# Own values and keys in two passes over the contraction, the last values step behind two output tiles, and the first norm without lag

## What was changed

It acts in three places. At the start, the own values and keys are computed in two passes of eight chunks each: values of chunks 0 to 7, keys of chunks 0 to 7, values of 8 to 15, keys of 8 to 15; the loads come in that order, with the key slabs in halves. The results of the first pass go to the f32 buffers `pv` and `pk`, and VectorE adds the second pass to them. The halo's eight products then run side by side, four chunks at a time. At the end of attention, the last values step comes behind the first two tiles of output block 2, ahead of tile 7 of block 1. In the first norm, every tile's scale factors follow its own statistics, `y1b` has eight buffers (two pairs share a place), the last tile is normalized in halves by ScalarE and VectorE and transposed in halves; the stores of tiles 0 and 1 are cut into blocks, and the load `gu(1, 0)` comes behind the last transpose. Semaphore counts are adapted throughout.

```diff
...
+    pv = [at(f"pv{i}", 512, F32, (160 + 2 * i) * KB) for i in range(8)]
+    pk = [at(f"pk{i}", 512, F32, (104 + 2 * i) * KB) for i in range(8)]
...
-    y1b = [at(f"y1b{i}", D, F16, (112 + 4 * i) * KB) for i in range(2)]
+    y1b = [at(f"y1b{i}", D, F16, (112, 116, 40, 44, 112, 116, 48, 52)[i] * KB) for i in range(8)]
...
+        def wpos(b, j):
+            if (b, j) == (0, 7):
+                return 9
+            if b == 1 and j < 2:
+                return 7 + j
+            return 8 * b + j
...
-                if b % 2 == 0:
-                    t.wait_ge(ve_p, 4 * r + b // 2 + 1)
+                if r == 2 or r == 3:
...
+            for q in range(2):
+                for k in range(8 * q, 8 * q + 8):
+                    t.wait_ge(ld_xv[k], 32)
+                    for j in range(8):
+                        if q == 1 and k == 8:
+                            free(j, 1)
+                        mm = t.matmul(bank(j), xo[:, T * k + 128 * j:T * k + 128 * j + 128],
+                                      wv[:, 512 * k:512 * k + 512], start=(k == 8 * q), stop=(k == 8 * q + 7))
+                        if k == 8 * q + 7:
+                            mm.then_inc(pe_p, 1)
+                for g in range(HKV):
+                    t.wait_ge(ld_wk[q][min(g, 2)], 16 if g < 2 else 32)
+                    for tt in range(2):
+                        free(2 * g + tt, 2 * q)
+                        for k in range(8 * q, 8 * q + 8):
+                            mm = t.matmul(bank(2 * g + tt), wk[:, 2048 * g + 128 * k:2048 * g + 128 * k + 128],
+                                          xo[:, T * k + 512 * tt:T * k + 512 * tt + 512],
+                                          start=(k == 8 * q), stop=(k == 8 * q + 7))
+                        mm.then_inc(pe_p, 1)
+            for c in range(4):
+                t.wait_ge(ld_halo[c // 2], 32)
                 for j in range(8):
-                    mm = t.matmul(bank(j), xo[:, T * k + 128 * j:T * k + 128 * j + 128],
-                                  wv[:, 512 * k:512 * k + 512], start=(k == 0), stop=(k == KC - 1))
-                    if k == KC - 1:
+                    if c == 0:
+                        free(j, 3)
+                    for k in range(4 * c, 4 * c + 4):
+                        xk = xh[:, HALO * k:HALO * k + HALO]
+                        if j < 4:
+                            mm = t.matmul(bank(j), xk[:, 128 * j:128 * j + 128], wv[:, 512 * k:512 * k + 512],
+                                          start=(k == 0), stop=(k == KC - 1))
+                        else:
+                            mm = t.matmul(bank(j), wk[:, 2048 * (j - 4) + 128 * k:2048 * (j - 4) + 128 * k + 128], xk,
+                                          start=(k == 0), stop=(k == KC - 1))
...
+            def wo_tile(b, j):
+                if j == 0 or (b, j) == (1, 2):
+                    t.wait_ge(ld_wo[b % 2], (64, 128, 128)[b - 1])
+                if b > 1:
+                    t.wait_ge(ve_wo, wpos(b - 1, j) + 1)
+                elif j < 4:
+                    t.wait_ge(ac_exp, NIT)
+                elif j < 6:
+                    t.wait_ge(ve_wo, wpos(0, j + 2) + 1)
+                else:
+                    t.wait_ge(ve_pv, 25 + j)
+                for h in range(HQ):
+                    mm = t.matmul(bank(j), attn[:, T * h + 128 * j:T * h + 128 * j + 128],
+                                  wo[b % 2][:, 512 * h:512 * h + 512], start=(h == 0), stop=(h == HQ - 1))
+                mm.then_inc(pe_wo, 1)
...
+                if n == NIT + 12:
+                    wo_tile(1, 0)
+                    wo_tile(1, 1)
+                    values(NIT // 4 - 1)
...
-                v.wait_ge(pe_p, 8 + 2 * g + 1)
...
+                v.tensor_copy(pk[j][:, :], bank(j)).then_inc(ve_p, 1)
+            for j in range(8):
+                v.wait_ge(pe_p, 16 + j + 1)
+                if j % 2 == 0:
+                    v.wait_ge(ve_p, j // 2 + 1)
+                else:
+                    v.wait_ge(ac_p, j // 2 + 1)
+                v.tensor_tensor(vT[:, 512 * (4 + j):512 * (4 + j) + 512], pv[j][:, :], bank(j),
+                                ALU.add).then_inc(ve_p, 1)
+            for j in range(8):
+                v.wait_ge(pe_p, 24 + j + 1)
+                if j % 2 == 0:
+                    v.wait_ge(ve_p, 4 + j // 2 + 1)
+                else:
+                    v.wait_ge(ac_p, 4 + j // 2 + 1)
+                a = TK * (j // 2) + HALO + 512 * (j % 2)
+                v.tensor_tensor(kT[:, a:a + 512], pk[j][:, :], bank(j), ALU.add).then_inc(ve_p, 1)
...
+            add_wo(1, 0)
+            add_wo(1, 1)
+            attn_out(NIT // 4 - 1)
+            add_wo(0, NQT - 1)
...
-            for n in range(NQT + 1):
-                if n < NQT:
-                    v.wait_ge(ld_xr[2][n // 4], 64)
-                    v.wait_ge(pe_wo, 24 + n + 1)
-                    sl = Sx[n][:, 1536:2048]
-                    v.tensor_tensor(sl, sl, bank(n), ALU.add).then_inc(ve_wo, 1)
-                    v.wait_ge(ve_wo, 24 + n + 1)
-                    v.bn_stats(bst[n][:, 18:24], sl).then_inc(ve_bn, 1)
-                    v.wait_ge(ve_bn, 24 + n + 1)
-                    v.bn_aggr(mv[n][:, :], bst[n][:, :]).then_inc(ve_ag, 1)
-                    v.wait_ge(ve_ag, n + 1)
-                    v.tensor_scalar(sd[n][:, :], mv[n][:, 1:2], EPS, None, ALU.add).then_inc(ve_ep, 1)
-                if 1 <= n < NQT + 1:
-                    m = n - 1
-                    v.wait_ge(ac_sd, m + 1)
-                    v.reciprocal(rs1[m][:, :], sd[m][:, :]).then_inc(ve_rs, 1)
-                    v.wait_ge(ve_rs, m + 1)
-                    v.scalar_tensor_tensor(nm1[m][:, :], mv[m][:, 0:1], -1.0, rs1[m][:, :], ALU.mult,
-                                           ALU.mult).then_inc(ve_nm, 1)
+            v.memset(eps[:, :], EPS).then_inc(ve_eps, 1)
+            for n in range(NQT):
+                v.wait_ge(ld_xr[2][n // 4], 64)
+                v.wait_ge(pe_wo, 24 + n + 1)
+                sl = Sx[n][:, 1536:2048]
+                v.tensor_tensor(sl, sl, bank(n), ALU.add).then_inc(ve_wo, 1)
+                v.wait_ge(ve_wo, 24 + n + 1)
+                v.bn_stats(bst[n][:, 18:24], sl).then_inc(ve_bn, 1)
+                v.wait_ge(ve_bn, 24 + n + 1)
+                v.bn_aggr(mv[n][:, :], bst[n][:, :]).then_inc(ve_ag, 1)
+                v.wait_ge(ac_sd, n + 1)
+                v.reciprocal(rs1[n][:, :], sd[n][:, :]).then_inc(ve_rs, 1)
+                v.wait_ge(ve_rs, n + 1)
+                v.scalar_tensor_tensor(nm1[n][:, :], mv[n][:, 0:1], -1.0, rs1[n][:, :], ALU.mult,
+                                       ALU.mult).then_inc(ve_nm, 1)
+            v.wait_ge(ve_nm, NQT)
+            v.wait_ge(pe_wo, 32)
+            v.tensor_scalar(y1b[NQT - 1][:, 1024:2048], Sx[NQT - 1][:, 1024:2048], rs1[NQT - 1][:, :], nm1[NQT - 1][:, :],
+                            ALU.mult, ALU.add).then_inc(ve_y7, 1)
...
+            for b in range(3):
+                for j in range(2):
+                    s.wait_ge(ve_wo, wpos(b, j) + 1)
+                    spill_block(j, b)
...
-                    m = n - 1
-                    s.wait_ge(ve_nm, m + 1)
-                    if m >= 2:
-                        s.wait_ge(ld_tr[m - 2], 16)
-                    s.activation(y1b[m % 2][:, :], Sx[m][:, :], AF.Identity, bias=nm1[m][:, :],
-                                 scale=rs1[m][:, :]).then_inc(ac_y1, 1)
+            s.wait_ge(ve_eps, 1)
+            for n in range(NQT):
+                s.wait_ge(ve_ag, n + 1)
+                s.activation(sd[n][:, :], mv[n][:, 1:2], AF.Sqrt, bias=eps[:, :]).then_inc(ac_sd, 1)
+                if n < 2:
+                    spill_block(n, 3)
+                s.wait_ge(ve_nm, n + 1)
+                if n in (4, 5):
+                    s.wait_ge(ld_tr[n - 4], 16)
+                if n >= 6:
+                    s.wait_ge(pe_wo, 32)
+                e = D if n < NQT - 1 else 1024
+                s.activation(y1b[n][:, 0:e], Sx[n][:, 0:e], AF.Identity, bias=nm1[n][:, :],
+                             scale=rs1[n][:, :]).then_inc(ac_y1, 1)
             s.wait_ge(ld_scl, 32)
...
-            for k in range(KC):
-                g.dma_start(wv[:, 512 * k:512 * k + 512], wv_ks[k, :, :]).then_inc(ld_xv[k], 16)
-                g.dma_start(xo[:, T * k:T * k + T], x_own[k, :, :]).then_inc(ld_xv[k], 16)
-            for i in range(HKV):
-                g.dma_start(wk[:, 2048 * i:2048 * i + 2048], wk_os[i, :, :]).then_inc(ld_wk[i], 16)
+            for q in range(2):
+                for k in range(8 * q, 8 * q + 8):
+                    g.dma_start(wv[:, 512 * k:512 * k + 512], wv_ks[k, :, :]).then_inc(ld_xv[k], 16)
+                    g.dma_start(xo[:, T * k:T * k + T], x_own[k, :, :]).then_inc(ld_xv[k], 16)
+                for i in range(HKV):
+                    a = 1024 * q
+                    g.dma_start(wk[:, 2048 * i + a:2048 * i + a + 1024],
```

(184 more changed lines are left out.)

3 lines of the change are left out of this document (1 added, 2 removed).

## The computation

```python
q = (x @ Wq).reshape(B, S, 16, 128).transpose(0, 2, 1, 3)      # x: (2, 4096, 2048)
k = (x @ Wk).reshape(B, S, 4, 128).transpose(0, 2, 1, 3)       # repeated for 4 heads each
v = (x @ Wv).reshape(B, S, 4, 128).transpose(0, 2, 1, 3)
scores = jnp.einsum('bhnqd,bhnkd->bhnqk', qb, kb) / 128        # window of 512 keys
attn = jnp.einsum('bhnqk,bhnkd->bhnqd', softmax(where(valid, scores, neg)), vb)
x = layernorm(x + attn @ Wo)
Wg, Wu, Wd = [(w - 128.0) * scale[:, None] for w, scale in ...]  # 2048 -> 8192 -> 2048
x = layernorm(x + (silu(x @ Wg.T) * (x @ Wu.T)) @ Wd.T)
```

## The kernel as it stood

| | before |
| --- | --- |
| time, median of 3 | 1673.16 us (1673.02 to 1675.7) |
| the profiled execution's own time | 1671.09 us |
| its span on the slowest core (core 1) | 1669.5 us |
| spans of the eight cores | 1663.0 to 1669.5 us |
| TensorE (PE) busy | 1628.3 us, 98% of the span |
| VectorE (DVE) busy | 941.7 us, 56% |
| ScalarE (ACT) busy | 444.4 us, 27% |
| GpSimd (POOL) busy | 303.9 us, 18% |
| chain that ended last | PE 94%, DMA 3%, POOL 1%, DVE 1%, issue 1% |

### Its profile

The page is one execution under the profiler, slowest core; times in us unless marked ns, Lnnn a source line. Parts: engine busy times, 40 slices in busy tenths (PEclk is TensorE's granted clock), DMA queues, the critical chain, the costliest instruction groups (busy, mean ns, idle before and its releaser), DMA issues.

```text
span 1669.5 us, 24042 instructions; the slowest of 8 cores (1663.0 to 1669.5 us)
## 1 busy us (share of the span) xinstructions
PE 1628.3 (98%) x7644; PEld 740.9 (44%) x7644; DVE 941.7 (56%) x1592; ACT 444.4 (27%) x629; POOL 303.9 (18%) x459
## 2 busy tenths in 40 slices
PE   6999999999799999999999999999999999999997
PEld 2444444444344444444444444444444444444443
DVE  0116666645678777777803331787777777344555
ACT  0116665402342333233210111223332332000022
POOL 6015555611000100101000000001001011011143
PEclk9999999999899999999999999999999999999999
DMA  9969999987877654444558678654444445897122
GB/s 148 176 107 139 145 149 162 161 165 175 140 139 137 129 112 91 90 88 77 100 117 176 132 145 158 131 101 77 86 92 89 89 76 104 173 221 134 26 87 115
DMA packets 161497, 206.96 MB, mean 124 GB/s; under 512 B 109536, under 2 KB 111712, under 8 KB 160224
## 3 DMA queue, kind: packets, MB, share of 16 engines
q0 software_dynamic: 40576, 136.33, 47.3%
q1 hardware_dynamic: 119504, 60.45, 17.3%
q10 hardware_dynamic: 1296, 8.65, 1.3%
HBM read 282.98 MB, written 25.17 MB: 185 GB/s over the span
## 4 chain that ended last, share of the span: by engine, by line
PE 94%; DMA 3%; POOL 1%; DVE 1%; issue 1%; ACT 0%; SPq 0%; DVEq 0%; ACTq 0%; POOLq 0%
PE ps L362 46%; PE ps L432 22%; PE ps L308 6%; PE ps L459 5%; PE ps L344 5%; PE ps L296 2%; DMA wk<-wk_os 2%; PE ps L233 2%; PE ps L278 1%; PE ps L280 1%; PE ps L325 1%; PE ps L285 1%; PE ps L255 1%; PE ps L247 1%; PE ps L241 1%; DMA yC<-y1b 1%
## 5 line engine op out<-in xcount | busy, mean ns | idle before, releaser
L432 PE MATMUL ps<-wd,ht 128*128 128x512 bf16 x1664 | 359.5, 379 | 0.7 <-DVE wd L522 0.7
L432 PEld LDWEIGHTS ps<-wd,ht 128*128 128x128 bf16 x1664 | 162.7, 98 | 197.3 <-issue 1.5
L362 PE MATMUL ps<-yT,cmb 128*128 128x512 f16 x1024 | 228.9, 382 | 11.7 <-DVE yT L615 11.7
L362 PE MATMUL ps<-yA,raw 128*128 128x512 f16 x1024 | 226.2, 379 | 0.0
L362 PE MATMUL ps<-yC,cmb 128*128 128x512 f16 x1024 | 226.2, 379 | 0.0
L362 PEld LDWEIGHTS ps<-yT,cmb 128*128 128x128 f16 x1024 | 100.7, 98 | 134.8 <-issue 15.7
L1046 POOL DMA_DIRECT2D raw<-wg_is x64 | 34.4, 537 | 682.5 <-PE ps L362 599.4
L362 PEld LDWEIGHTS ps<-yA,raw 128*128 128x128 f16 x1024 | 100.2, 98 | 120.8
L362 PEld LDWEIGHTS ps<-yC,cmb 128*128 128x128 f16 x1024 | 100.2, 98 | 120.8
L547 DVE TENSOR_REDUCE mins<-ps 128x1 f32<-128x640 f32 x128 | 105.3, 822 | 79.3 <-PE ps L285 79.2
L915 ACT ACTIVATE raw<-raw 128x2048 f16<-128x2048 f16 x64 | 121.8, 1904 | 49.0 <-DMA raw<-wg_is 47.7
(11 more groups left out here) (117 smaller groups left out, 1728.8 us busy)
## 6 DMA issues: line engine op xcount, KB each, us to landing
raw<-wg_is POOLq DMA_DIRECT2D x64, 512.0 KB, 6.8
raw<-wu_is POOLq DMA_DIRECT2D x64, 512.0 KB, 8.8
wd<-wd_bs POOLq DMA_DIRECT2D x52, 512.0 KB, 8.3
wq<-wq_os POOLq DMA_DIRECT2D x16, 512.0 KB, 34.1
wo<-wo_bs POOLq DMA_DIRECT2D x16, 512.0 KB, 7.3
Sx<-x_res POOLq DMA_DIRECT2D x32, 256.0 KB, 6.8
y1s<-Sx ACTq DMA_DIRECT2D x8, 1024.0 KB, 4.6
ybk<-y1s SPq DMA_DIRECT2D x32, 256.0 KB, 11.2
```

What stands on the lines that cost most here:

```text
L362: mm = t.matmul(bank((14 * p + x) % 8), w[:, 128 * k:128 * k + 128], y[:, 512 * k:512 * k + 512], start=(k == 0), stop=(k == 7))
L432: mm = t.matmul(bank(j), hcols((4 * s + c) % HALF, 128 * j, 128), wd[w % 4][:, 512 * c:512 * c + 512], start=(n == 0 and c == 0), stop=(n ...
```

## Timing with the edit

Change in run time: -0.59%.

The changed kernel takes 1664.71 us (median of 3, 1662.8 to 1665.6), against 1673.16 before. The ratio to the kernel before is 0.9941, with a 95% interval of 0.9924 to 0.9958: 9.9 us less (7.0 to 12.7); the two medians lie 8.5 us apart, within that interval. It is faster, by about half of the 20 us forecast, and the time lies above the range.

A forecast was written before the change was run, and what follows sets the result against it. TensorE bounds the kernel, so only its idle stretches can be won: 7.7 (start) + 2.5 (last values) + 8.3 + 1.5 (first norm) = 20.0 us, giving 1653 us, between 1648 and 1660.

The forecast's parts named there:

- Start: forecast 7.7 us: Own values and keys at the start: two passes fill TensorE's loading time, keys end at 69.1 instead of 76.7, 7.7 us won.
- later loads stay ahead: At the start, after the first half slab at 27.4, loads precede need: chunk 15 at 52.4 with 72 matmuls behind it.
- Last values step: forecast 2.5 us: End of attention: two output tiles fill TensorE's 2.5 us wait at the last values, winning 2.5 us.
- the way to end slower: Queue limits everywhere: slower half slabs and late output block 3 weights could lose 20 us and more, 1677 us; slower, chance 0.03.
- First norm: forecast 8.3 + 1.5 us: First norm: free buffer and halved last tile start the fifth product at 439.9, not 448.2, 8.3 us; clock gives 1.5.
- where 1.5 us were counted: First norm: the 32 matmuls after the wait took 9.73 against 7.07 us; a shorter wait gives back 1.5 of 2.7.

## Looking back

### Why the prediction was wrong

**The main cause of the measured time.** The change makes the kernel faster (ratio 0.9941, 9.9 us; in the profiled execution the mean span of the eight cores fell by 7.5 us) because it shortens two of TensorE's waits: the first scores come 4.5 us earlier and the stretch from the last output tile to the last gate and up product is 6.4 us shorter, on the mean of the eight cores. It is not 20 us faster above all because the stretch between, from the last scores to the last output tile, got 4.4 us longer (102.2 to 106.6) where 2.5 us were forecast to be won. There TensorE now waits 3.65 us for the weights of output block 4, and the granted clock falls behind that wait on seven cores. Two parts of the change make these weights late, and the forecast's sum priced neither: the new order leaves 6.7 us less between their release and their need, and the stores of tiles 0 and 1, moved into this stretch by blocks, slow the load queue. With these stores alone put back to the norm the stretch took 103.0 us and the kernel 1661.05; with the order of the last values step put back as well, 101.3. With the order alone put back it still took 107.1, since then the last values step waits. With stores and order as changed, but two loads moved behind block 4's weights, it took 101.1 and the kernel 1660.26.

**Start: forecast 7.7 us, measured 4.5.** That the second pass fills the loading time is right: the keys end at 71.9 us on the mean and not at 76.7. The step that failed is "later loads stay ahead". It priced every load at 2.5 us a chunk and counted only TensorE's matmuls from the first half slab on, to end at 69.1. On the mean of the cores the keys begin 0.7 us later than forecast (28.1 us, not 27.4); from there TensorE waits 1.2 us for second halves of key slabs, 0.2 for own tokens and 0.4 for VectorE, which holds the PSUM banks, and its work takes 42.1 us and not 41.7. The chain that ended last of the changed kernel on core 4 (start us, us, what) shows nearly unbroken work:

```profile
29.17 13.97 PE ps L253 x64
43.15 13.81 PE ps L244 x64
56.96 7.01 PE ps L253 x32
64.13 0.70 DVE kT L582
65.01 7.07 PE ps L253 x32
72.12 3.61 PE ps L265 x16
```

but the keys begin at 29.2 there, and VectorE's copies and sums hold the PSUM banks for 1.2 and 1.1 us. On core 1 it is the loads: TensorE's waits there between 27 and 118 us are

```profile
PE ps L253 <- DMA wk<-wk_os: 3.4, 2, 3.1
PE ps L253 <- DVE vT L573: 1.2, 1, 1.2
```

The last two half slabs, forecast for 59 us, come at 68.0. The masks are fetched at that time by another queue; with that fetch behind the halo the waits for second halves fell from 1.2 to 0.2 us on the mean, and the first scores came at 112.1 us and not 113.4.

**Last values step: forecast 2.5 us, measured a loss.** The two tiles do fill the wait: it is gone on all eight cores. But the 2.5 us were the profiled core's wait, the longest of the eight; the mean was 1.0. And the forecast named the price of the order, output weights "ordered two tiles later", as the way to end slower, but for block 3, and took it to need a slower queue everywhere. It is block 4 that waits, 3.65 us on the mean, since its weights are last in a row of loads that is released when the last tile of block 1 is done: on one core 47.8 us were left from release to need instead of 54.5, of which the row had needed at most 48.6. With two of the gate and up loads moved behind these weights the stretch took 101.1 us.

**The moved stores: not in the sum at all.** The change cuts the stores of tiles 0 and 1 into blocks and issues them as soon as a block is added; the forecast does not mention it. By single profiled executions they cost 3.6 us with the new order and 5.8 with the old, where two kernels alike in this stretch differed by 1.9. In the new order part of it is the wait for block 4's weights; in the old it is the last values step, which waits 3.6 us on the mean instead of 1.0 before the change, while the last of the transposes that it needs lands 9.6 us after its issue (6.1 with the stores put back too, 7.3 before, each on the mean of the cores). The Trainium skill's page "DMA: Bandwidth & Descriptors", section "Issuing engines are not separate DMA queues", says that transfers started by different engines run on the same 16 DMA engines and interleave. The traces agree: beside 0.52 MB of stores and 0.82 MB of another queue, the load queue moved 7.04 MB in 45 us on one core instead of 7.57; with the stores alone put back, 7.55 on the mean of the cores, against 7.14 with them and 7.72 before the change.

**First norm: forecast 8.3 + 1.5 us, measured 6.4.** The mechanism was right; the sizes were off. The wait of the fifth product fell to 4.2 us on every core, where 3.4 was expected. Timeline of the changed kernel on core 1 (start us, us, instruction, idle before):

```profile
427.31 7.07 PE L395 MATMUL ps<-yA,raw 128*128 128x512 f16 x32
...
430.53 1.24 ACT L1000 ACTIVATE y1b<-Sx,nm,rs 128x1024 f16<-128x1024 f32 x1 [0.68 <-DVE nm L655]
...
438.59 8.75 PE L395 MATMUL ps<-yT,cmb 128*128 128x512 f16 x32 [4.20 <-DVE yT L678]
```

Before, the last normalization began 7.3 us after its factors were ready, for want of a buffer; now it follows them at once and ends at 431.8, but from there to the product takes 6.8 us and not 6.2. Then the 11.7 us that the forecast started from were again the largest of eight (9.6 to 11.7, mean 10.45), so 6.25 us were won. And the clock gave back little where 1.5 us were counted: the 32 matmuls behind the wait, 7.07 us at the full clock, took 8.75 on core 1 and not 9.73, but 9.02 on the mean of the cores and not 9.20.

What stays open: why the load queue's rate differs from core to core, and what the constants' load, which the new order also brings into the stretch of block 4's weights, costs by itself; no run put it back alone.

### What to carry to other kernels

Read a wait on all cores before it is priced: the profiled core is the slowest one, and each of its two waits priced here (11.7 and 2.5 us) was the longest of the eight, against means of 10.45 and 1.0. For each load that is in time, note how long it is released ahead of its need and what stands before it in its queue; an order of work that brings the need closer spends that lead, here 6.7 of 54.5 us, when about 5.9 were to spare. A store brought forward into an idle engine's time is not free when the DMA engines are full there.

### What the runs showed of the hardware

The granted clock made most of the waits for block 4's weights cost more than their own length. In the changed kernel it fell to 0.50, the 1.2 GHz level, behind the waits of seven cores (2.10 to 5.59 us), and the 128 matmuls took 29.47 to 30.59 us; on core 1, behind 2.45 us, it stayed at 1.00, the 2.4 GHz level, and they took 27.79. So 1.7 to 2.8 us came on top of the wait, and its length alone does not tell whether they come: core 0 paid behind 2.10 us, core 1 did not behind 2.45.

With stores in the same stretch the DMA transposes landed later. Beside 0.52 MB of stores (13.7% of the DMA engines over 18 us on one core) the last eight transposes took 4.4 us to land, the mean of the cores' medians, and 2.8 us without the stores; on the core that differed most it was 7.0 and 2.6 us.
